# Fewer zero matmuls, column inputs loaded in four steps, and a new order of the calls in a fused four-part transformer kernel

## What was changed

Zeros stand in front of every fourth score group, no longer every second, and the four zero matmuls at the end of the mixture go. The column inputs (two of 1,024 KB, one of 128 KB, three of 112 KB, one of 64 KB and small ones) are loaded after the keys of batch 3, in four steps that wait for exponentials 16, 20, 26 and 28 of 64. The load of the exp table moves ahead of the high part of batch 0's queries and keys. In the lists of ScalarE, VectorE, GpSimd and TensorE calls change places; the column embedding and the normalisation of the first pair move behind the last maximum.

```diff
@@ stage 2, SyncE
                 for b in range(K_EARLY, B):
                     store_keys(w, sp, b)
+                for b in range(K_EARLY, B):
                     sp.wait_ge(w.k_stored[b], 16)
@@ stage 2, ScalarE
                 roots(1, B, 2)
+                nc.scalar.activation(w.table[:, 6:7], w.ident[:, 0:1], ACT.Exp)
                 first_part(w, act, 0)
...
                     evacuate_x(b)
-                nc.scalar.activation(w.table[:, 6:7], w.ident[:, 0:1], ACT.Exp)
@@ stage 2, TensorE
                     queries_keys(w, 1, kk)
-                w.keep_warm(4, 0)
@@ load_columns
-def load_columns(w, sp):
+def load_columns(w, sp, exponentials):
     for name, dst in w.columns.items():
+        if name in exponentials:
+            sp.wait_ge(w.S3["exp_done"], exponentials[name])
         src = w.a[name]
@@ stages 3 and 4, SyncE
-                    if b == K_EARLY:
-                        load_columns(w, sp)
+                load_columns(w, sp, {"col_emb": NX, "w_cols": NX + 4, "proj": NX + 10, "proj_b": NX + 12})
@@ stages 3 and 4, GpSimd
+                add_bias(0)
+                exponents()
+                add_bias(1)
+                add_bias(2)
                 parts_of(1)
-                exponents()
+                pad(2)
+                pad(3)
                 parts_of(2)
-                add_bias(0)
-                pad(2)
-                add_bias(1)
-                pad(3)
-                add_bias(2)
                 add_bias(3)
...
@@ stages 3 and 4, VectorE
+                prepare()
+                evacuate_queries(0, 0)
+                evacuate_queries(0, 1)
                 keep_first_raw()
-                evacuate_queries(0, 0)
-                prepare()
-                evacuate_queries(0, 1)
...
-                column_squares()
                 maximum(2, 0)
...
-                column_vectors()
                 maximum(2, 3)
...
-                evacuate_columns()
                 maximum(3, 2)
                 place_maxima(3, 0)
+                maximum(3, 3)
                 add(1)
-                radicand(0)
-                maximum(3, 3)
-                normed(0)
                 maximum(3, 4)
                 maximum(3, 5)
+                weigh(2)
                 place_maxima(3, 1)
-                weigh(2)
+                column_squares()
+                radicand(0)
+                column_vectors()
+                normed(0)
+                evacuate_columns()
+                add(2)
+                scale_by_gate()
                 lengths(0)
...
@@ scores, TensorE
-                    if i % 2 == 0 and not (b == B - 1 and i >= NX // 2):
+                    if i % 4 == 0 and not (b == B - 1 and i >= NX // 2):
                         w.keep_warm(1, SCORE + n % SRING)
@@ stages 3 and 4, TensorE, from score group 11 of batch 3 on
                 scores(3, 11)
-                column_half(0, 0)
+                project_out(2)
+                turn_columns()
                 scores(3, 12)
                 scores(3, 13)
+                turn_rows(0)
                 outputs(3, 2)
                 scores(3, 14)
+                column_half(0, 0)
                 scores(3, 15)
-                project_out(2)
+                column_half(0, 1)
+                similar(0)
+                hidden(0)
+                outputs(3, 3)
+                gate_logits(0)
                 column_half(0, 2)
-                outputs(3, 3)
-                column_half(0, 1)
-                gate_logits(0)
+                column_half(0, 3)
                 turn_outputs(3)
...
```

More of the change, by code:

```diff
@@ L1185, in _ @@
                 power(2)
+                residual(0)
                 power(3)
                 power(4)
-                residual(0)
                 residual(1)
                 power(5)
+                power(6)
                 residual(2)
                 residual(3)
-                power(6)
                 power(7)
@@ L1279, in _ @@
                 early_queries(1, 0)
-                evacuate_keys(0, 1)
                 early_queries(2, 1)
                 early_queries(1, 1)
+                evacuate_keys(0, 1)
                 keep_raw(2)
@@ L1293, in _ @@
                 exp(0, 4)
+                exp(0, 5)
                 later_queries(1, 2)
                 later_queries(1, 1)
-                exp(0, 5)
                 exp(0, 6)
-                evacuate_keys(2, 0)
                 exp(0, 7)
-                evacuate_keys(2, 1)
                 exp(0, 8)
@@ L1304, in _ @@
                 exp(0, 11)
+                evacuate_keys(2, 0)
+                evacuate_keys(2, 1)
+                take_values(3)
                 exp(0, 12)
-                take_values(3)
                 exp(0, 13)
@@ L1311, in _ @@
                 exp(1, 1)
+                evacuate_o(0)
+                exp(1, 2)
                 later_queries(2, 2)
-                evacuate_o(0)
-                later_queries(2, 1)
-                exp(1, 2)
                 exp(1, 3)
                 exp(1, 4)
+                later_queries(2, 1)
                 exp(1, 5)
-                evacuate_keys(3, 0)
                 exp(1, 6)
                 exp(1, 7)
-                evacuate_keys(3, 1)
                 exp(1, 8)
+                evacuate_keys(3, 0)
                 exp(1, 9)
@@ L1326, in _ @@
                 exp(1, 11)
+                evacuate_keys(3, 1)
                 exp(1, 12)
@@ L1333, in _ @@
                 evacuate_o_n(0)
-                evacuate_o(1)
                 exp(2, 2)
-                exp(2, 3)
                 later_queries(3, 2)
                 later_queries(3, 1)
+                exp(2, 3)
                 exp(2, 4)
                 exp(2, 5)
+                evacuate_o(1)
                 exp(2, 6)
@@ L1346, in _ @@
                 exp(2, 11)
-                evacuate_o_n(1)
                 exp(2, 12)
@@ L1350, in _ @@
                 exp(2, 14)
+                evacuate_o_n(1)
                 exp(2, 15)
@@ L1353, in _ @@
                 exp(3, 1)
-                evacuate_o(2)
                 exp(3, 2)
-                evacuate_rows(0)
                 exp(3, 3)
                 exp(3, 4)
+                evacuate_o(2)
                 exp(3, 5)
@@ L1363, in _ @@
                 exp(3, 9)
+                evacuate_o_n(2)
                 exp(3, 10)
                 exp(3, 11)
-                evacuate_o_n(2)
                 exp(3, 12)
                 exp(3, 13)
+                evacuate_rows(0)
                 exp(3, 14)
@@ L1372, in _ @@
                 gate_hidden(0)
+                gate_tanh(0)
                 evacuate_o(3)
-                gate_tanh(0)
                 gelu(0, 0)
                 gelu(0, 1)
+                softmax_tanh(0)
+                evacuate_o_n(3)
                 gelu(0, 2)
                 gelu(0, 3)
-                softmax_tanh(0)
-                evacuate_o_n(3)
                 gelu(0, 4)
@@ L1387, in _ @@
                 gate_tanh(1)
-                softmax_tanh(1)
                 gelu(1, 0)
@@ L1394, in _ @@
                 gelu(1, 5)
+                softmax_tanh(1)
                 gelu(1, 6)
@@ L1581, in _ @@
                 place_maxima(0, 0)
+                maximum(0, 3)
                 evacuate_queries(1, 0)
-                maximum(0, 3)
                 maximum(0, 4)
@@ L1589, in _ @@
                 maximum(1, 1)
-                evacuate_queries(2, 0)
                 maximum(1, 2)
                 place_maxima(1, 0)
+                evacuate_queries(2, 0)
                 maximum(1, 3)
@@ L1601, in _ @@
                 maximum(2, 1)
-                evacuate_queries(3, 0)
                 maximum(2, 2)
                 place_maxima(2, 0)
-                column_vectors()
+                evacuate_queries(3, 0)
                 maximum(2, 3)
+                evacuate_queries(3, 1)
                 maximum(2, 4)
-                evacuate_queries(3, 1)
                 maximum(2, 5)
@@ L1614, in _ @@
                 maximum(3, 1)
-                evacuate_columns()
                 maximum(3, 2)
                 place_maxima(3, 0)
+                maximum(3, 3)
                 add(1)
-                radicand(0)
-                maximum(3, 3)
-                normed(0)
                 maximum(3, 4)
                 maximum(3, 5)
+                weigh(2)
                 place_maxima(3, 1)
-                weigh(2)
+                column_squares()
[5 more added lines that the diff above has]
+                scale_by_gate()
                 lengths(0)
-                scale_by_gate()
-                add(2)
                 logits(0)
+                pick(0)
                 weigh(3)
-                pick(0)
                 evacuate_mask(0)
@@ L1634, in _ @@
                 weigh_columns(0, 1)
+                add(3)
                 weigh_columns(0, 2)
-                add(3)
+                weigh_columns(0, 3)
                 radicand(1)
-                weigh_columns(0, 3)
```

(128 more changed lines are left out.)

## What the kernel has to compute

```python
x = x + tanh(g_xattn[0]) * L0_xattn(layernorm(x), ...)   # depooling of context rows by a mask
x = x + tanh(g_ffn[0])   * L0_ffn(layernorm(x), ...)     # weights mixed from 8 experts by a gate
x = x + tanh(g_xattn[1]) * L1_xattn(layernorm(x), ...)   # 16 heads of 16, 375 context keys + 112 own
x = x + tanh(g_ffn[1])   * L1_ffn(layernorm(x), ...)     # "columns"

def _L1_xattn_ref(x, context, w_qkv, w_proj, b_proj):
    ...
    attn = jnp.einsum('bhnd,bhmd->bhnm', q * scale, k)
    attn = jax.nn.softmax(attn, axis=-1)
    out = jnp.einsum('bhnm,bhmd->bhnd', attn, v)
    return out.transpose(0, 2, 1, 3).reshape(B, N, C) @ w_proj.T + b_proj

def _L1_ffn_ref(x, col_emb, gate_w1, gate_b1, gate_w2, gate_b2, W_cols, b_cols, proj_w, proj_b, ln_g, ln_b):
    similarity = jnp.einsum('bsd,cd->bsc', _l2norm(x), _l2norm(col_emb))
    gate_values = jax.nn.sigmoid(gelu(x @ gate_w1 + gate_b1) @ gate_w2 + gate_b2)
    logits = similarity + gate_values
    mask = one_hot(top_1(logits))
    weights = mask * jax.nn.softmax(logits, axis=-1)
    cols = gelu(jnp.einsum('bsd,cdn->bscn', x, W_cols) + b_cols) * weights[..., None]
    y = cols.reshape(Bq, Sq, -1) @ proj_w + proj_b + x
    ...                                                  # layer norm of y with ln_g, ln_b
```

## Where the time went without the edit

| | before |
|---|---|
| time, median of 3 runs (lowest to highest) | 248.45 us (247.28 to 249.28) |
| time of the profiled execution | 250.32 us |
| its span, slowest core (core 4) | 248.4 us |
| spans of cores 0 to 7 | 243.5, 244.6, 246.5, 241.2, 248.4, 244.4, 245.2, 247.7 us |
| mean granted clock of cores 0 to 7 | 0.986, 0.986, 0.985, 0.994, 0.979, 0.986, 0.980, 0.980 |
| TensorE busy on core 4 | 226.2 us, 91% |
| VectorE, ScalarE, GpSimd busy on core 4 | 177.8, 112.0, 35.1 us |

### Its profile

One profiled execution on the slowest core, in us unless ns is written; L12 is line 12 of the kernel. 1 busy time (PEld: TensorE's weight loads), 2 busy tenths in 40 slices (PEclk: granted clock), 3 DMA queues, 4 the chain that ended last, 5 costly groups with the idle time before them and its releaser, 6 DMA issues. The chain is left out here.

```text
span 248.4 us, 5265 instructions; the slowest of 8 cores (241.2 to 248.4 us)
## 1 busy us (share of the span) xinstructions
PE 226.2 (91%) x2068; PEld 172.5 (69%) x2068; DVE 177.8 (72%) x409; ACT 112.0 (45%) x234; POOL 35.1 (14%) x71
## 2 busy tenths in 40 slices
PE   5999999999999989997989976499999999999890
PEld 1456588999999979986444544367676788779670
DVE  6819645978598896993857676179898863598665
ACT  6355370245403255054366575176686567401500
POOL 5000000000000000000008193350000200066011
PEclk9999999999999999999999999589999999999997
DMA  6999997497679999997209999600000000000101
GB/s 128 294 340 338 330 341 260 174 276 248 235 173 326 246 353 211 190 179 172 93 3 192 217 197 148 117 7 1 3 3 3 3 0 3 0 0 3 38 0 37
DMA packets 18010, 36.52 MB, mean 147 GB/s; under 512 B 1937, under 2 KB 13698, under 8 KB 15554
## 3 DMA queue, kind: packets, MB, share of 16 engines
q1 hardware_dynamic: 17834, 36.06, 55.2%
q10 hardware_dynamic: 152, 0.13, 0.2%
HBM read 33.03 MB, written 2.77 MB: 144 GB/s over the span
## 5 line engine op out<-in xcount | busy, mean ns | idle before, releaser
L907 PEld LDWEIGHTS banks<-s_gate_sel,s_tw 128*128 128x128 f32 x416 | 48.3, 192 | 1.4 <-issue 1.0
L907 PE MATMUL banks<-s_gate_sel,s_tw 128*128 128x64 f32 x416 | 48.2, 273 | 0.0
L1413 DVE TENSOR_REDUCE s_neg_max<-banks 112x3 bf16<-112x1464 f32 (+1 forms) x24 | 36.3, 1514 | 9.3 <-PE banks L1714 8.9
L1236 ACT ACTIVATE s_prob<-banks 128x448 f32<-128x448 f32 x64 | 32.3, 543 | 21.3 <-PE banks L1744 17.8
L137 PE MATMUL banks<-zeros 128*128 128x512 bf16 x116 | 37.7, 433 | 2.3 <-DVE zeros L403 1.2
L726 DVE SCALAR_TENSOR_TENSOR s_m_dve<-s_tw,s_gate,s_m_dve 128x256 f32<-128x256 f32 x84 | 35.4, 479 | 1.5 <-PE banks L950 1.1
L829 ACT ACTIVATE s_act_t<-banks,s_bias 128x112 f32<-128x112 f32 x32 | 8.7, 355 | 50.2 <-PE banks L938 38.6
L137 PEld LDWEIGHTS banks<-zeros 128*128 128x128 bf16 x116 | 12.3, 109 | 16.9 <-issue 7.9
L1744 PE MATMUL banks<-s_q_t,s_k_t 112*128 112x112 bf16 x256 | 22.1, 218 | 0.4 <-ACT s_prob L1236 0.4
L1744 PEld LDWEIGHTS banks<-s_q_t,s_k_t 112*128 112x128 bf16 x256 | 16.8, 100 | 7.8 <-issue 3.0
L745 DVE TENSOR_TENSOR s_m<-banks,s_base 128x512 f32<-128x512 f32 x26 | 17.8, 683 | 0.7 <-PE banks L907 0.7
(11 more groups left out here) (253 smaller groups left out, 346.0 us busy)
## 6 DMA issues: line engine op xcount, KB each, us to landing
s_tw<-in_tw SPq DMA_DIRECT2D x16, 1024.0 KB, 11.9
k_parts<-s_k_split SPq DMA_DIRECT2D x4, 564.0 KB, 11.1
s_k_t<-k_parts SPq DMA_DIRECT2D x4, 564.0 KB, 15.0
s_base<-in_w_t SPq DMA_DIRECT2D x16, 128.0 KB, 13.0
s_v<-in_ctx_v SPq DMA_DIRECT2D x4, 408.0 KB, 16.1
s_k_raw<-in_ctx_k SPq DMA_DIRECT2D x4, 376.0 KB, 11.0
s_k_t<-k_parts SPq DMA_DIRECT2D x4, 376.0 KB, 14.7
s_weights<-in_weights SPq DMA_DIRECT2D x1, 1024.0 KB, 15.1
```

Of the source, the lines that this page charges most:

```text
L907: last = nc.tensor.matmul(w.bank(n % RING)[:, u * B * ER:(u + 1) * B * ER], tile(u), sel, start=True, stop=True)
L1236: nc.scalar.activation(prob[t % 2][:, c, :], w.bank(SCORE + n % SRING, P, TILE), ACT.Exp, scale=DH ** -0.5).then_inc(S["exp_done"], 1)
L1413: nc.vector.tensor_reduce(neg_max[half][:, ROWS + first:ROWS + end, 0], w.banks[0:T, MAX:MAX + end - first, 0:NKEY], AX.X, ALU.max, negate ...
```

## Expected

TensorE was taken to bound the kernel's second half, its largest loss one hole there. From 248.4 us, minus 8 (hole), minus 2 (zeros), plus 1.5 (later work) gave about 240 us; predicted 240.0, range 236.0 to 245.0.

## Measured

The kernel now needs 1.3% more time.

| | before | after |
|---|---|---|
| time, median of 20 runs each | 249.19 us | 251.34 us |
| ratio, with its 95% interval | | 1.0126 (1.0096 to 1.0155) |
| profiled execution, span of its slowest core | (above) | 250.72 us, 248.8 us |
| spans of cores 0 to 7 | (above) | 242.5, 244.2, 245.1, 242.4, 248.8, 245.6, 244.0, 244.3 us |
| mean granted clock of cores 0 to 7 | (above) | 0.990, 0.984, 0.984, 0.990, 0.966, 0.991, 0.997, 0.984 |

The change made the kernel 1.3% slower; 240 us was forecast.

What follows compares the result with a forecast made beforehand.

Steps and rivals of the forecast that it cites:

- The old hole: TensorE standing still 1.1 to 4.9 us amid eight transposes in the second half; removing the column loads should end it.
- its price: Score part: without the hole core 4 should end near 240 us, counted as minus 8 us.
- the late thing is the instruction stream: At the old hole in the score part: instructions arrive late behind the queued loads; wait up to 4.9 us.
- the 7.2 us of span between two cores: Second half: 3.8 us more hole costs 7.2 us of span, since the cold clock adds as much again.
- The fewer zeros: 14 zeros dropped before score groups, 4 at the mixture's end, 0.43 us each; counted as minus 2 of 8 us.
- plus 1.5: First pair's normalisation waits until after the last maximum and column vectors, and columns' work starts later: 1.5 us added.
- The way to the other side: Late instructions move behind a new column load; fewer zeros let the clock fall twice: 251 us; slower by over 1% 0.05.
- The sum: Whole kernel: 248.4 - 8 - 2 + 1.5, about 240 us.
- The move of the exp table, counted as 0: The table load leaves the mixture's tail but delays the high part by nearly its length: 0 us.

## Looking back

### Why the prediction was wrong

The main cause of the slowdown is a new hole in TensorE's work, some 23 us before the end, and the low clock behind it. After the change TensorE waits 3.1 us for the column mask of the second pair of batches, on all cores (0.75 us before, on core 4). Behind this wait the granted clock fell on seven of the eight cores of the profiled execution, on the slowest one to about half for some 14 us, and the stretch from the last row transpose to the last projection, here called the tail, which was 19.4 us on every core before, took 21.7 to 27.7 us. With nothing but 13 zero matmuls in that wait it took 21.7 or 21.8 us on all cores, and the kernel ran at 0.988 of the time before instead of 1.013.

Point by point:

- **The old hole was read rightly, its price a little high.** The forecast took TensorE's wait of 1.1 to 4.9 us in the score part for an effect of the queued column loads, and expected it to vanish with them. It vanished, and the score part (from the first transpose of split keys to the last row transpose) went from 88.5 to 94.1 us down to 87.7 to 88.9. With the loads put back alone (beside the zeros in the new hole), holes of 1.8 to 10.1 us came back and the ratio rose from 0.988 to 1.021. That the late thing is the instruction stream was not tried by itself, but the traces fit: all 16 of these holes end 1.4 to 1.8 us after a 16 KB packet of instructions has landed. The price was 8 us and core 4 gained 6.3 in the score part. Of the 7.2 us of span between two cores that the forecast put down to the hole, 1.5 lay ahead of the score part (it began at 128.9 and at 127.4 us); and of the four cores left out of that comparison one does not fit it (a hole of 4.7 us with a span of 246.5, where 4.1 us went with 247.7).
- **The fewer zeros were priced at 2 us, which stays open.** With the zeros put back alone the score part grew from 87.8 to between 88.2 and 88.8 us on six cores: about half a microsecond. It also began about 1 us later, but cores differ by 3 us in this, so 2 us may be near or somewhat high. As a reason for counting 2 the forecast gave that VectorE was busy for 7.3 of 8 us behind the old hole; that is the second window, and in the first it was 5.1. They did not cost the clock: it was 1.00 in the windows of core 4 from 140 to 220 us of the profiled run, and with the zeros back the low clock of the tail stayed.
- **The step that failed is the order of the calls, "plus 1.5".** It was priced as work that starts later, in front of the tail, and nothing was counted for what TensorE does while the second pair's mask is made. In its place the tail cost core 4 8.3 us (27.7 against 19.4). The later work of the first pair cost little: one new wait of 0.8 us for the transposed column embedding, inside a score part that was shorter than before all the same. Small moves behind it opened the hole. On TensorE half a column group went from in front of the mask transpose to behind it: putting it back took the wait from 3.3 to 2.5 us. On VectorE the first pair's totals went behind the second pair's lengths: before, they ran while GpSimd computed a power; now VectorE stands still for 0.8 us there and does the totals later. With this swap undone as well the wait was 0.8 us, the clock stayed at 1.00 behind it, the tail was 19.4 us again, and the kernel took 244.08 us, a ratio of 0.982. Between the runs with and without this swap of two calls lie 2.4% of the time. In both runs the calls of GpSimd and TensorE stood in their old places; the swap was not undone by itself.
- **The way to the other side was half right.** The forecast named one course by which the kernel could get slower, a clock that falls, at 251 us, close to the 251.34 measured. But it put the hole at the new loads and blamed the missing zeros; waits for nothing shown stayed at 1.6 us at the most in the profiled runs that had the loads in their new place, and the hole that counts waits for VectorE's mask. That its figure came so close is luck.
- **One theory of this study fell.** Some of VectorE's short instructions with two inputs take 0.65 us instead of 0.16, while GpSimd adds its residuals. Moving these additions ahead of GpSimd's power left the ratio at 1.013: the slow stretch moved from the finish of the first pair to the lengths of the second, both on the way to the mask.
- **The sum mixed two measures.** It starts from the span of the slowest core, 248.4 us, where the time of that execution was 250.32. The 1.9 us between them were left out.

The 244.08 us of the repaired tail, with spans of 238.5 to 241.7 us, are what is left of the forecast 240: the loads' gain was there, and a clock lost in the last 25 us took it and more. The move of the exp table, counted as 0, and the new order of the score groups were not tried by themselves.

On core 4 the wait of 3.1 us was followed by a granted clock of 0.50 at 228 to 236 us. The Trainium skill, page "TensorE: Matmul & The Clock Gate", section "HAM oscillation — how this bites in real kernels" (HAM is its name for what sets this clock), tells of a kernel in which waits between groups of matmuls throttle the engine, so that the next group starts cold. The trace agrees on core 4 and on six others; on core 6 the same wait left the clock at 1.00.

VectorE's short instructions with two inputs took 0.65 us beside GpSimd's residual additions and 0.16 us without them. The Trainium skill, page "SBUF — State Buffer", section "Who interferes with whom", says that a VectorE instruction with two SBUF inputs contends with a GpSimd instruction that reads SBUF. The trace agrees, with these two numbers.

### What to carry to other kernels

When a change takes a hole out of the busiest engine, look for the place where that engine will wait next, and count what work stands in front of that wait on its own list and on the list that releases it. A wait of two or three microseconds on TensorE is not priced by its length: read the granted clock behind it, on all cores, since the slowest one sets the time. Zero matmuls put into one suspected hole tell its clock from its length without moving anything else.

### What was not expected of the hardware

- The same wait cost very different amounts. Behind 3.1 us on each of eight cores of one execution of the changed kernel the tail took 21.7 us on one core, 23.1 to 23.4 on six and 27.7 on one. In each of 20 executions at least one core had a mean clock of 0.966 or less.
- On core 4 of the changed kernel the clock stayed at 0.50 from 228 to 236 us although TensorE is shown busy 4.00 of 4.00 us in both windows; it was back at 1.00 in the window from 240 us.
- Waits about half as long as the longest old hole (4.9 us) were enough: with TensorE's calls and GpSimd's additions back in place a wait of 2.5 us lost the clock on five of eight cores; with VectorE's swap undone too, 0.8 us lost it on none.
